# A graph network's attended pass: per-node sums made transposed and given back, messages one supertile ahead, squares on ScalarE

### Which function is being tuned?

```python
# third layer, after the scores a of each edge and head
ae = jnp.exp(a - amax[dst])
asum = jax.ops.segment_sum(ae, dst, num_segments=n)
attn = ae / asum[dst]
h = jax.ops.segment_sum(m * attn[:, :, None], dst, num_segments=n)
h = _typed_linear(h.reshape(n, H * D), Wa, ntype)
alpha = jax.nn.sigmoid(skip)[ntype][:, None]
x = x + (h * alpha + x_in * (1.0 - alpha))
# fourth layer's input
h = jnp.maximum(_layernorm(x, axis=-1), 0.0)
```

### What does the change do?

The masks become the moving operand, up to three node tiles wide, and the messages the stationary one, so that the sums come out transposed (68 x 896, `sum_ps`). ScalarE copies them to SBUF (`flat`), and seven matmuls against the identity give them back node by node (`agg_ps`, now one buffer). Messages and weights of supertile j+1 are made in turn j. In the norm, ScalarE squares, and the product with the inverse deviation and the clamp at zero are one VectorE instruction. `spans(k)` gives the stretches of columns that chunk k's mask covers in the two PSUM banks.

```diff
-        agg_ps = [pb(f"agg_ps{h}", [P, G7, W68]) for h in range(2)]
+        sum_ps, agg_ps = [pb(f"sum_ps{b}", [W68, BT * P]) for b, _, _ in PARTS], pb("agg_ps", [P, G7, W68])
...
-            def divide(n, h):
+            def divide(n):
...
-                v.wait_ge(s.placed.sem, s.placed.at(n + 1))
+                v.wait_ge(s.returned.sem, s.returned.at(n + 1))
...
             def normalise(n, h, i):
...
-                after(v, s.picked, n)
-                layernorm_relu(nc, g, v, many, n, xo[h][:], xc[:], sq[:], st, hid[:]).then_inc(s.summed.sem, 1)
+                many.link(v, nc.vector.tensor_reduce(total, xo[h][:], AX, ALU.add))
+                many.link(v, nc.vector.tensor_scalar(mean, total, 1.0 / D, None, ALU.mult))
+                nc.vector.tensor_tensor(xc[:], xo[h][:], bc(mean), ALU.subtract).then_inc(s.centred.sem, 1)
+                v.wait_ge(s.squared.sem, s.squared.at(n + 1))
+                nc.vector.tensor_reduce(ssq, hid[:], AX, ALU.add).then_inc(ns.squares.sem, 1)
+                v.wait_ge(ns.root.sem, ns.root.at(n + 1))
+                many.link(v, nc.vector.reciprocal(rstd, std))
+                nc.vector.scalar_tensor_tensor(hid[:], xc[:], 0.0, bc(rstd), ALU.max, ALU.mult).then_inc(s.summed.sem, 1)
...
-            def pair(i):
-                for h in range(2):
-                    j = 2 * i + h
-                    messages(j, h)
+            def pair(i, final=False):
+                for h in range(2):
+                    j = 2 * i + h
+                    if not (final and h):
+                        messages(j + 1, 1 - h)
                     if started(j - 1):
-                        divide(j - 1, 1 - h)
+                        divide(j - 1)
...
-                    for q in range(G7):
-                        chunks = [k for k in range(q - 1, q + 2) if k >= 0]
-                        for k in chunks:
-                            mm = nc.tensor.matmul(agg_ps[h][:, q], band_m[h][:, k, q - (k - 1)], msg[h][:, k], start=(k == chunks[0]),
-                                                  stop=(k == chunks[-1]))
-                    mm.then_inc(s.placed.sem, 1)
+            def sums(n, h):
+
+                pe.wait_ge(s.ready.sem, s.ready.at(n + 1))
+                pe.wait_ge(s.counted.sem, s.counted.at(n + 1))
+                after(pe, s.flat, n)
+                opened = set()
+                for k in range(KC):
+                    for b, c0, c1, b0, b1 in spans(k):
+                        mm = nc.tensor.matmul(sum_ps[b][:, c0:c1], msg[h][:, k], band_m[h][:, k].rearrange("p b e -> p (b e)")[:, b0:b1],
+                                              start=b not in opened, stop=(k == last_chunk(b)), skip_group_check=True)
+                        opened.add(b)
+                mm.then_inc(s.placed.sem, 1)
+
+            def give_back(n):
+
+                pe.wait_ge(s.flat.sem, s.flat.at(n + 1))
+                after(pe, s.agg, n)
+                for q in range(G7):
+                    mm = nc.tensor.matmul(agg_ps[:, q], flat[:, bass.ts(q, P)], g.ident[0:W68, 0:W68], start=True, stop=True)
+                mm.then_inc(s.returned.sem, 1)
+
+            def pair(i):
+                for h in range(2):
+                    j = 2 * i + h
+                    sums(j, h)
                     if started(j - 1):
                         project(j - 1)
                     if started(j - 2):
                         turn(j - 2)
+                    give_back(j)
                     if started(j - 1):
                         apply(j - 1)
                     if started(j - 2):
...
+            def take_sums(n):
+
+                act.wait_ge(s.placed.sem, s.placed.at(n + 1))
+                after(act, s.returned, n)
+                for b, c0, c1 in PARTS:
+                    last = nc.scalar.activation(flat[:, c0:c1], sum_ps[b][:, 0:c1 - c0], ACT.Copy)
+                last.then_inc(s.flat.sem, 1)
+
+            def square(n):
+
+                act.wait_ge(s.centred.sem, s.centred.at(n + 1))
+                after(act, s.picked, n)
+                nc.scalar.activation(hid[:], xc[:], ACT.Square).then_inc(s.squared.sem, 1)
+                deviation(nc, g, act, n, st)
...
-                    weights(j, h)
+                    if not (final and h):
+                        weights(j + 1, 1 - h)
                     if started(j - 2):
-                        deviation(nc, g, act, j - 2, st)
+                        square(j - 2)
+                    take_sums(j)
                     if started(j - 1):
                         take_typed(j - 1)
                     if started(j - 2):
                         take_hidden(j - 2, h, i - 1)
                         take_parts(j - 2, h, i - 1 + h)
```

More of the change, by code:

```diff
@@ L1717, in fast_attended @@
         band_m, msg = two("band_m", [P, KC, BAND, P]), two("msg", [P, KC, W68])
-        den, rden, rt = sb("den", [P, G7, HEADS]), sb("rden", [P, G7, HEADS]), [sb(f"rt{t}", [P, G7, HEADS]) for t in range(2)]
+        den, rt = sb("den", [P, G7, HEADS]), [sb(f"rt{t}", [P, G7, HEADS]) for t in range(2)]
         typed, typed_t = sb("typed", [P, G7, 2, D]), sb("typed_t", [P, G7, P])
         xo, hid = two("xo", [P, G7, D]), sb("hid", [P, G7, D])
-        xc, sq, st = sb("xc", [P, G7, D]), sb("sq", [P, G7, D]), sb("st", [P, 5, G7])
+        xc, st, flat = sb("xc", [P, G7, D]), sb("st", [P, 5, G7]), sb("flat", [W68, SN])
         ht, part = two("ht", [D + 1, SN]), sb("part", [P, G7, P])
-        agg_ps = [pb(f"agg_ps{h}", [P, G7, W68]) for h in range(2)]
+        sum_ps, agg_ps = [pb(f"sum_ps{b}", [W68, BT * P]) for b, _, _ in PARTS], pb("agg_ps", [P, G7, W68])
         t_ps = [pb(f"t_ps{b}", [P, BT * P]) for b, _, _ in PARTS]
@@ L1726, in fast_attended @@
         o_ps = pb("o_ps", [P, G7, D])
-        few, many = Links(s.chain, 3), Links(ns.chain, 6)
+        few, many = Links(s.chain, 3), Links(ns.chain, 3)
         block = ctx.enter_context(nc.Block())
@@ L1752, in messages @@
                                         w.unsqueeze(3).to_broadcast([P, KC, HEADS, HD]), ALU.mult).then_inc(s.ready.sem, 1)
-            def divide(n, h):
+            def divide(n):
                 few.begin(n)
-                v.wait_ge(s.placed.sem, s.placed.at(n + 1))
-                few.link(v, nc.vector.tensor_scalar(den[:], agg_ps[h][:, :, D:W68], 1e-30, None, ALU.max))
-                few.link(v, nc.vector.reciprocal(rden[:], den[:]))
+                v.wait_ge(s.returned.sem, s.returned.at(n + 1))
+                few.link(v, nc.vector.tensor_scalar(den[:], agg_ps[:, :, D:W68], 1e-30, None, ALU.max))
+                few.link(v, nc.vector.reciprocal(den[:], den[:]))
                 for t in range(2):
-                    last = nc.vector.tensor_tensor(rt[t][:], rden[:], g.share[:, t, bass.ts(n, G7)].unsqueeze(2).to_broadcast([P, G7, HEADS]), ALU.mult)
+                    last = nc.vector.tensor_tensor(rt[t][:], den[:], g.share[:, t, bass.ts(n, G7)].unsqueeze(2).to_broadcast([P, G7, HEADS]), ALU.mult)
                 few.link(v, last)
@@ L1766, in divide @@
                     last = nc.vector.tensor_tensor(typed[:, :, t].rearrange("p q (h d) -> p q h d", h=HEADS),
-                                                   agg_ps[h][:, :, 0:D].rearrange("p q (h d) -> p q h d", h=HEADS),
+                                                   agg_ps[:, :, 0:D].rearrange("p q (h d) -> p q h d", h=HEADS),
                                                    rt[t][:].unsqueeze(3).to_broadcast([P, G7, HEADS, HD]), ALU.mult)
@@ L1771, in normalise @@
             def normalise(n, h, i):
+                total, mean, ssq, std, rstd = (st[:, k] for k in range(5))
                 many.begin(n)
@@ L1792, in _ @@
             last.then_inc(s.ones.sem, 1)
-            long_turns(v, NJ // 2, 2, pair)
-            divide(NJ - 1, 1)
+            messages(0, 0)
+            pair(0)
+            pair(1)
+            with v.Fori(2, NJ // 2 - 1) as i:
+                pair(i)
+            pair(NJ // 2 - 1, True)
+            divide(NJ - 1)
             normalise(NJ - 2, 0, NJ // 2 - 1)
@@ L1834, in pair @@
                     j = 2 * i + h
-                    pe.wait_ge(s.ready.sem, s.ready.at(j + 1))
-                    pe.wait_ge(s.counted.sem, s.counted.at(j + 1))
-                    after(pe, s.agg, j - 1)
-                    for q in range(G7):
-                        chunks = [k for k in range(q - 1, q + 2) if k >= 0]
-                        for k in chunks:
-                            mm = nc.tensor.matmul(agg_ps[h][:, q], band_m[h][:, k, q - (k - 1)], msg[h][:, k], start=(k == chunks[0]),
-                                                  stop=(k == chunks[-1]))
-                    mm.then_inc(s.placed.sem, 1)
+                    sums(j, h)
                     if started(j - 1):
@@ L1907, in pair @@
                         take_parts(j - 2, h, i - 1 + h)
-            long_turns(act, NJ // 2, 2, pair)
-            deviation(nc, g, act, NJ - 2, st)
+            weights(0, 0)
```

(14 more changed lines are left out.)

### What did one profiled run look like?

How to read it: one execution, slowest core, us unless ns; L and a number is a source line. 1 busy time by engine, 2 the same in 40 slices (tenths; PEclk the granted TensorE clock), 3 DMA queues, 4 the chain that set the end, 5 groups by cost and what they waited for, 6 DMA issues and landing times. The chain is left out here.

```text
span 10010.0 us, 146301 instructions
## 1 busy us (share of the span) xinstructions
PE 7709.4 (77%) x36512; PEld 5428.8 (54%) x36512; DVE 6209.0 (62%) x15413; ACT 1504.9 (15%) x3731; POOL 5189.2 (52%) x5339
## 2 busy tenths in 40 slices
PE   0009997888878888788878887788888858888899
PEld 0005552333333333688874474477768847777666
DVE  7989996766767777555544454457873334444454
ACT  0001113333300000000001121123330011111121
POOL 0007706666667777677767717726667710000565
PEclk9999998989989999555559968868985556666899
DMA  1018995666656566322224463346764422222465
GB/s 42 13 21 297 323 335 201 229 229 229 229 192 224 213 222 220 97 60 61 60 58 114 118 183 90 94 122 158 178 170 129 127 64 59 56 55 55 127 161 142
DMA packets 1505284, 1440.56 MB, mean 144 GB/s; under 512 B 1092401, under 2 KB 1213170, under 8 KB 1505194
## 3 DMA queue, kind: packets, MB, share of 16 engines
q1 hardware_dynamic: 807210, 1016.75, 30.7%
q10 hardware_dynamic: 527744, 231.26, 8.8%
q0 software_dynamic: 170240, 191.58, 8.4%
HBM read 505.45 MB, written 941.88 MB: 145 GB/s over the span
## 5 line engine op out<-in xcount | busy, mean ns | idle before, releaser
L2247 DVE TENSOR_TENSOR fl_y<-fl_y_ps,fl_by 128x384 f32<-128x384 f32 x2352 | 1174.2, 550 | 679.7 <-PE fl_y_ps L2240 669.2
L2240 PE MATMUL fl_y_ps<-wy,fl_xt 64*128 64x384 f32 x4704 | 1191.6, 561 | 30.3 <-ACT fl_xt L2587 29.3
L1996 POOL DMA_INDIRECT fm_far<-PT,fm_idx x448 | 434.0, 969 | 1477.9 <-DMA fm_feat<-win_feat 1348.7
L1146 POOL DMA_INDIRECT f_far<-T,f_idx x896 | 866.8, 967 | 508.8 <-issue 259.5
L2488 POOL DMA_INDIRECT fl_far<-Y,fl_idx x896 | 866.0, 967 | 492.1 <-issue 252.4
L2491 POOL DMA_INDIRECT fl_near<-Y,fl_rec x896 | 864.1, 964 | 277.1 <-issue 276.2
L2508 PE MATMUL fl_agg_ps<-fl_band_b,fl_near 128*64 128x384 f32 (+2 forms) x2240 | 668.0, 421 | 273.6 <-DMA fl_near<-Y,fl_rec 271.4
L1174 PE MATMUL f_agg_ps<-f_band_m,f_far 128*64 128x256 f32 (+2 forms) x2240 | 639.3, 423 | 255.6 <-DMA f_far<-T,f_idx 215.2
L2508 PE MATMUL fl_agg_ps<-fl_band_f,fl_far 128*64 128x256 f32 (+2 forms) x2240 | 663.9, 433 | 195.5 <-DMA fl_far<-Y,fl_idx 152.6
L2240 PEld LDWEIGHTS fl_y_ps<-wy,fl_xt 64*128 64x128 f32 x4704 | 500.1, 202 | 561.7 <-DVE fl_y L2247 255.0
L2690 PE MATMUL fl_agg_ps<-fl_far,fl_band_f 128*128 128x64 f32 x2240 | 571.6, 426 | 162.7 <-DMA fl_near<-Y,fl_rec 153.4
(11 more groups left out here) (340 smaller groups left out, 14020.0 us busy)
## 6 DMA issues: line engine op xcount, KB each, us to landing
Y<-fl_y SPq DMA_DIRECT2D x112, 4032.0 KB
Y<-y_y SPq DMA_DIRECT2D x56, 4032.0 KB
KV<-ct_qkv ACTq DMA_DIRECT2D x56, 896.0 KB
fl_dst<-win_dst SPq DMA_DIRECT2D x56, 512.0 KB
fq_dst<-win_dst SPq DMA_DIRECT2D x56, 512.0 KB
f_own<-T SPq DMA_DIRECT2D x112, 224.0 KB
f_scale<-dinv_row SPq DMA_DIRECT2D x112, 224.0 KB
UT<-f_ut ACTq DMA_DIRECT2D x56, 448.0 KB
```

Of the source, the lines that this page charges most:

```text
L1146: pool.indirect_dma_start(out=far[h][:, k], out_offset=None, in_=g.T0[:], in_offset=bass.IndirectOffsetOnAxis(ap=idx[h][:, 0, k:k + 1], ax ...
L2240: return nc.tensor.matmul(y_ps[u % banks][:], xt[r0:r1, bass.ts(q % BT, P)], weights[r0:r1, c * YC:(c + 1) * YC], start=True, stop=True)
L2247: return nc.vector.tensor_tensor(y[:, q, part], y_ps[u % banks][:], by[:, part], ALU.add)
```

### How fast was the old version?

| | |
|---|---|
| time, median of 3 runs (range) | 10002.9 us (10000.5 to 10012.92) |
| profiled execution: time, span | 10011.86 us, 10010.0 us |
| busy over the whole span: PE, PEld, DVE, ACT, POOL | 77%, 54%, 62%, 15%, 52% |
| attended pass, 8170 to 9310 us: busy PE, PEld, DVE, ACT | 938.72, 892.33, 544.85, 186.91 us of 1140 |

### What was predicted before the run?

TensorE was taken to bound the attended pass: 12.4 us a supertile at the full clock, taken as 14.4 with a clock dip and waits; 6.0 us saved times 56 is 334 us, so 9670 us, range 9590 to 9830.

### Did it help?

Run time went down by 4.3%.

The changed kernel takes 9578.14 us (median of 4 runs, 9567.22 to 9589.52) against 10006.76 us: ratio 0.9572, 95% interval 0.9555 to 0.9588.

The account below looks back on a forecast made before the run.

Parts of the forecast that it names:

- the idle time goes: Ahead of the sums: TensorE's 3.76 us idle per supertile goes, with messages ready one supertile ahead.
- VectorE's norm: Ahead of the sums: the previous supertile's normalise, beside ScalarE's stores, holds back messages; TensorE idles 3.76 us.
- the narrow moving operand as the reason for the slow sums: In the sums: a 68-wide moving operand runs at clock 0.50, 8.79 us; ten wide matmuls would take 4.60 us.
- 12.4 us of TensorE's work: Per supertile at full clock: sums 4.60, project 0.85, turn 1.65, give back, apply and parts 1.77 us each.
- the dip of the clock behind the narrow products: In give back, apply and parts: narrow work in a row probably dips the clock; 14.4 us a supertile taken.
- the squares on ScalarE are held up by the stores: In VectorE's chain, about 11 to 12 us a supertile: ScalarE's stores may delay the squares, so some waits return.
- The slower outcome that was named: In the attended pass: clock at half throughout, 23.0 us a supertile, 10,150 us in all; chance of slower 0.09.

### Why the time fell, and where the prediction went wrong

**The main cause.** TensorE no longer idles ahead of each supertile's sums (the messages of 7 x 128 nodes, summed by node), and so its clock stays at the higher level. Before, it waited up to 3.8 us per supertile, 185.3 us in all, for a copy of 0.23 us on ScalarE, that of the messages' weights. This copy stood behind ScalarE's copy of the products called parts and the issue of three stores of the turn before. TensorE's clock then was 0.66 over the pass. With that one copy moved one supertile ahead in the kernel before, and nothing else changed, the kernel took 9482.98 us (0.9470 of before, 0.9455 to 0.9486): clock 0.99 in 500 us of the pass, 10.7 us a supertile instead of 20.2. Of those 9.5 us only 3.6 are the idle time; nearly all the rest is the same sums and the two transpositions behind them (project and turn) at about twice the speed, the sums alone 4.58 us instead of 8.79. The complete change took 9578.14 us (0.9572) with the clock at 0.96 over the pass. It contains this move, and the rest of it costs about 95 us; with messages and weights put back into their own turn the changed kernel took 9820.10 us.

The course of the clock in the kernel before, in windows: the start of the sums, the product with Wa, parts, and the idle time ahead of the next sums (stretch, length, busy us of PE, PEld, DVE, ACT and POOL, granted clock, DMA share, GB/s):

```profile
8812.60:8815.00 2.40, 2.27 (x11) 2.28 (x11) 2.11 (x6) 0.19 (x1) 0.00 (x0) 0.53 0.94 240
...
8826.10:8828.00 1.90, 1.90 (x16) 1.88 (x16) 0.00 (x0) 0.96 (x2) 0.00 (x0) 0.92 0.00 0
8828.00:8829.60 1.60, 1.60 (x15) 1.44 (x13) 1.39 (x3) 0.00 (x0) 0.00 (x0) 1.00 0.00 0
8829.60:8833.00 3.40, 0.03 (x1) 0.00 (x0) 1.90 (x4) 1.25 (x4) 0.00 (x0) 1.00 0.38 86
```

Between the first of these rows and the second the clock stood at 0.50. It was back at 1.00 by parts, and over the idle time the row still shows 1.00: the fall shows in the row of the sums behind an idle time, the first one here.

The Trainium skill describes this on the page "TensorE: Matmul & The Clock Gate", section "HAM oscillation — how this bites in real kernels": waits between groups of matmuls let the clock fall, and each group then starts slow. This case's trace agrees: in the changed kernel without the move ahead, the clock was 0.54 in the first 3.7 us of a supertile's sums, behind 3.4 us of idle time.

Why the copy came so late, ScalarE's rows show: it began at 8812.37, just behind the third store's issue (8811.45 to 8811.93), while VectorE's part of the same messages had been ready since 8796.93. By the Trainium skill's page "TensorE: Matmul & The Clock Gate", section "Architectural detail: the array is 16× 32×32, not 1× 128×128", ScalarE takes its instructions strictly in order; the copy's place in these rows agrees with that.

**Right: the idle time goes, and the kernel is faster by some hundred microseconds.** The prediction saw 3.76 us of idle time ahead of the sums and named the stores on ScalarE. It named VectorE's norm beside them, which was wrong: VectorE's messages were 16 us early.

**Wrong: the narrow moving operand as the reason for the slow sums.** The prediction put the slow sums, 8.79 us at granted clock 0.50, down to a moving operand only 68 wide, and took 4.60 us for wide ones. With the narrow operand and no idle time the sums took 4.58 us at clock 1.00, and with the wide one 4.48. So the 4.60 came out by luck, the clock having risen for another reason: rewriting the sums was worth 0.1 us a supertile and brought a give-back of 1.6 us. The change with the norm's squares on VectorE differs from the kernel before with the messages and weights ahead by little more than the rewritten sums and their give-back: 9540.42 against 9484.69 us, so the rewriting cost about 56 us. Only with the idle time left in place does the rest of the change help: without the move ahead it took 9820.10 us against about 10,010 before. There the clock was back at 1.00 within the sums instead of staying low through sums, project and turn. That the wide operand is the reason is likely, but not shown alone.

**Wrong in size, and the step that put the time out of the range: the dip of the clock behind the narrow products.** The prediction had 12.4 us of TensorE's work a supertile at the full clock and added 2 us, for a dip in the row of narrow products (give back, apply with Wa, parts) and for waits. Measured: 12.6 us, so the 2 us were 0.2. There was no dip, the clock was 1.00 in the steady state. The row took 4.8 us (8606.70 to 8611.49) instead of 5.3 and the sums 4.48 instead of 4.60, so that the work is about 11.8 us by TensorE's busy share (46.72 us of 50); the rest, 0.8 us, is nearly all the wait ahead of turn, 0.6 to 1.1 us at a time. So 7.6 us a supertile were saved, not 6.0; at 56 supertiles that is about 425 us, and 429 were measured. A dip of the kind that was forecast does occur, but not in the change: with each give-back matmul done three times, TensorE was busy without a gap, and the clock still fell to 0.58 in apply, 0.50 in parts and 0.50 in the first half of the sums; that kernel took 9949.09 us, in one run.

**Right: the squares on ScalarE are held up by the stores.** The prediction had named this as a possible wait. VectorE waited 2.8 us a supertile for them (153.9 us in 55). With the square, scaling and clamp back on VectorE the kernel took 9540.42 us, 38 us less than with the change, and TensorE's wait ahead of turn fell from 29.1 to 3.7 us in 500. Taking this work from VectorE made the chain through VectorE longer.

**The slower outcome that was named**, all of the pass at the half clock and 10,150 us, did not come: the clock rose with the idle time gone.

**Left open.** Why TensorE's clock fell without any idle time in the one run with the threefold give-back, while the narrow sums behind apply and parts held 1.00 in the kernel with only messages and weights ahead. The two rows of products differ in the partitions used (68 against 128) as well as in the matmuls themselves; the runs do not separate these.

### What carries over to other kernels?

Where the granted clock is low and TensorE idles once per turn, find the instruction that ends the idle time before rewriting any matmul: here a wait of 3.6 us a supertile cost 9.5 us, since the clock behind it was half. Look at what stands ahead of that instruction on its own engine; a copy of 0.23 us behind the issue of three stores cost this kernel 5% of its time. And try the parts of a change alone: here one of three brought all the gain, and the other two gave 95 us of it back.

### What did the runs show of the hardware?

- Behind idle time of 3.4 to 3.8 us the clock did not recover alike in all dense work. In the kernel before, the narrow sums ran 8.7 us without a gap and stayed at 0.50; the wide ones of the changed kernel without the move ahead were back at 1.00 some 3.7 us after their start.
- The clock fell without idle time in one run: to 0.50 in fully busy windows, behind 42 give-back instructions in a row.
- The same FP32 sums took about as long either way round at the full clock: 40 instructions with a 128-wide stationary and a 68-wide moving operand took 4.58 us, 20 with a 68-wide stationary and up to 384-wide moving one took 4.48.
- Behind the issue of three stores on ScalarE (0.38, 0.49 and 0.48 us each, with gaps) the next copy began 2.3 us after the copy ahead of them had ended.
